# A transformer block on one core: within an attention step the value products come first, then the max product, then the scores

**Profile.** The page is one execution under the profiler, slowest core; times in us unless marked ns, Lnnn a source line. Parts: engine busy times, 40 slices in busy tenths (PEclk is TensorE's granted clock), DMA queues, the critical chain, the costliest instruction groups (busy, mean ns, idle before and its releaser), DMA issues. The chain is left out here.

```text
span 1967.5 us, 55165 instructions
## 1 busy us (share of the span) xinstructions
PE 1915.5 (97%) x21382; PEld 1182.7 (60%) x21382; DVE 1233.3 (63%) x3283; ACT 937.3 (48%) x1997; POOL 1423.1 (72%) x1627
## 2 busy tenths in 40 slices
PE   4999999999999999999999999999999999999999
PEld 3566666666666666666666666666654444444444
DVE  7787588668768866876886688577736563122221
ACT  4465556556565565665565556556732212120110
POOL 1799999999999999999999999999950002131221
PEclk6999999999999999999999999999999999999999
DMA  6342252254215224422522332244146520000000
GB/s 212 68 80 40 47 101 55 48 85 74 60 33 120 50 50 76 80 50 46 106 50 45 65 68 47 45 83 106 37 147 220 213 86 1 22 0 21 5 16 22
DMA packets 301812, 136.79 MB, mean 70 GB/s; under 512 B 248576, under 2 KB 285696, under 8 KB 300032
## 3 DMA queue, kind: packets, MB, share of 16 engines
q1 hardware_dynamic: 301568, 133.43, 30.3%
HBM read 49.48 MB, written 25.17 MB: 38 GB/s over the span
## 5 line engine op out<-in xcount | busy, mean ns | idle before, releaser
L816 POOL TENSOR_TENSOR pl<-p 128x512 f16<-128x512 f32 (+3 forms) x1280 | 1137.7, 919 | 38.7 <-ACT p L655 35.6
L655 ACT ACTIVATE p<-a_ps 128x512 f32<-128x512 f32 (+3 forms) x1280 | 677.4, 532 | 552.9 <-PE a_ps L588 331.1
L731 DVE TENSOR_REDUCE mpart<-a_ps 128x1 f32<-128x512 f32 x768 | 508.5, 685 | 130.9 <-PE a_ps L572 126.4
L604 PE MATMUL a_ps<-v,p 128*128 128x65 f16 x4352 | 527.7, 193 | 6.1 <-POOL pl L816 5.6
L606 PE MATMUL a_ps<-v,p 128*128 128x64 f16 x4352 | 530.2, 194 | 0.0
L608 PE MATMUL a_ps<-v,pl 128*128 128x65 f16 x4352 | 527.0, 192 | 0.0
L604 PEld LDWEIGHTS a_ps<-v,p 128*128 128x128 bf16 x4352 | 412.5, 97 | 109.5 <-issue 7.6
L606 PEld LDWEIGHTS a_ps<-v,p 128*128 128x128 bf16 x4352 | 405.9, 97 | 108.1
L588 PE MATMUL a_ps<-q_lm,k_h 128*128 128x512 f16 (+3 forms) x1280 | 444.4, 347 | 0.0
L587 PE MATMUL a_ps<-q_hh,k_hl 128*128 128x512 f16 (+3 forms) x1280 | 443.5, 347 | 0.0
L572 PE MATMUL a_ps<-k_hl,q_hh 128*128 128x512 f16 (+3 forms) x1280 | 428.8, 348 | 8.6 <-issue 4.6
(11 more groups left out here) (101 smaller groups left out, 2278.0 us busy)
## 6 DMA issues: line engine op xcount, KB each, us to landing
yh<-attn_scratch SPq DMA_DIRECT2D x32, 512.0 KB, 4.5
raw<-ffn_t SPq DMA_DIRECT2D x12, 1024.0 KB, 5.1
attn_scratch<-o_turn SPq DMA_DIRECT2D x32, 256.0 KB, 3.0
attn_scratch<-o_turn_late SPq DMA_DIRECT2D x32, 256.0 KB, 3.1
wraw<-w_in_t SPq DMA_DIRECT2D x8, 768.0 KB, 5.1
resid_scratch<-raw SPq DMA_DIRECT2D x4, 1024.0 KB, 4.4
raw<-w_out_t SPq DMA_DIRECT2D x16, 256.0 KB, 3.7
x<-resid_scratch SPq DMA_DIRECT2D x4, 1024.0 KB, 8.2
```

The source lines that it names most:

```text
L604: nc.tensor.matmul(o, weights, v[:, par, j, 0:VU], start=(j == 0 and t == 0), stop=False, skip_group_check=True)
L655: nc.scalar.activation(p32[:, i % RING, r * P:CHUNK], sbank(i)[:, r * P:CHUNK], ACT.Exp, scale=SCALE).then_inc(exp_done, 1)
L731: nc.vector.reduce_max(mpart[:, u % 2, t, kk:kk + 1], bank, AX.X).then_inc(maxs_used, 1)
L816: nc.gpsimd.tensor_tensor(pl[:, i % RING, cols], p32[:, i % RING, cols], p_high[:, i % RING, cols], ALU.subtract).then_inc(low_ready, 1)
```

**Timings so far.**

| | before |
|---|---|
| median time | 1968.36 us |
| profiled execution, its time / its span | 1969.3 us / 1967.5 us |
| TensorE busy | 1915.5 us (97%) |
| GpSimd busy | 1423.1 us (72%) |
| VectorE busy / ScalarE busy | 1233.3 us / 937.3 us |
| low parts (L816, GpSimd) | 1280, 1137.7 us |
| exponentials (L655, ScalarE) | 1280, 677.4 us |
| stretch 250 to 430 us, one group long: TensorE / GpSimd busy | 177.90 us / 171.72 us of 180 |
| stretch 790 to 970 us: TensorE / GpSimd busy | 179.06 us / 172.41 us of 180 |

**Computes.**

```python
y = x * rsqrt(mean(x * x) + RMS_EPS) * rms_w
y = einsum('bsm,cm->bsc', y, w_in)        # q: 32 x 64, k: 8 x 64, v: 8 x 64
q, k = _rope(q), _rope(k)
qk = einsum('bghsd,bgxpd->bghsp', q, k) * DQK ** (-0.5)
qk = where(causal, qk, -inf)
attn = softmax(qk, axis=-1)
o = einsum('bghsp,bgxpd->bghsd', attn, v)
y = einsum('bsc,mc->bsm', o, w_out)
```

**Modification.** Within a slot of TensorE's loop the value products of the step five back come first, then the first max product, then the scores; before, the order was scores, max product, value products. The projection, the further max products and the value products that start a unit come behind these, as before. Nothing changes on the other engines, or behind the loop.

```diff
                 for step, job, pieces in part:
-                    if step is not None and step >= HEAD:
-                        scores(step)
-                    for piece in pieces[:1]:
-                        max_piece(*piece)
                     used = step - PV_LAG if step is not None else -1
                     starts_unit = used in FIRST_STEP
                     if used >= 0 and not starts_unit:
                         values(used)
+                    for piece in pieces[:1]:
+                        max_piece(*piece)
+                    if step is not None and step >= HEAD:
+                        scores(step)
                     if job:
                         project(*job[1:])
                     for piece in pieces[1:]:
```

**Outcome.** Run time went up by 1.1%.

The changed kernel takes 1992.24 us (median of four runs, 1990.98 to 1992.83), the kernel before 1969.95 us in the same comparison (four runs, 1967.94 to 1972.57): a ratio of 1.0114, with a 95% interval of 1.0101 to 1.0126. It is slower by about 22 us. The profiled spans are 1991.0 and 1967.5 us.

The account below looks back on a forecast made before the run. TensorE was taken as the limit in attention, GpSimd close behind. Seven group-end waits growing 0.58 us each add 4.1 us, less some tenths where max products cover exponentials, giving 1972.0 us, range 1967.5 to 1978.

Parts of the forecast that it names:

- What bounds the kernel, and that only waits can change: In attention, TensorE is the limit with GpSimd close behind; no instruction added or removed, so only waits can act.
- The shift: Within a step, scores come 0.58 us later and in-group value products 0.65 us earlier; slack shrinks by about 1.2 us.
- The group's end: GpSimd's busy run ends 0.58 us later; seven waits for low parts grow from 0.6 to about 1.2 us, 4.1 us together.
- Inside the group I expect hardly a new wait.: Mid-group value products: hardly a new wait; step 154's would find their low part done a tenth or two of a microsecond before.
- The way to the other side: GpSimd's backlog absorbs the shift, group-start exponential waits go; time near 1967 us, no slower; no separate chance given.

**Why the prediction was wrong.**

**The main cause.** I predicted 1972.0 us and at most 1978; the changed kernel took 1992.24 us. It became 22 us slower because the value products inside each group now wait for GpSimd's low parts. Slack is here the time from the end of a step's low part to the start of its value products; a group has 160 steps. The value products of a step moved 0.65 us forward in TensorE's stream and its scores 0.58 us back, and where GpSimd runs behind, about 1.0 us of slack went (2.07 to 1.04 us at step 98). At steps 66, 67, 106 and 124 of a group the kernel before had 0.3 to 0.5 us to spare, and at 68 none. The waits ahead of value products rose from 9.6 to 32.0 us, which is 22.4 of the 25.0 us by which all of TensorE's waits grew in the two traces. Three changes of the kernels bear on it. With the old order kept and the value products a step nearer to their scores, the kernel took 2006.45 us, with nearly the same waits at the same steps: nearness is enough, the new order is not needed. With the new order and the value products a step farther away, these waits fell to 12.2 us, though the kernel still took 1985.7 us, as waits for transfers came in their place. With GpSimd's low parts cut to at most 256 columns, they fell to 2.7 us and the two orders came within 8.9 us of each other (1972.44 and 1963.52 us).

**What bounds the kernel, and that only waits can change.** I had TensorE as the limit and no work added. Right: no piece changed its cost, and the 25.0 us of added waits cover the 24.3 us by which TensorE's stretch of attention grew.

**The shift.** I put the scores 0.58 us later and the value products 0.65 us earlier, a loss of slack of about 1.2 us. At steps 56 to 58 it was 1.23 us, at step 98 1.03 us. Right in kind and nearly in size.

**The group's end.** I expected GpSimd's busy run to begin and to end 0.58 us later, and each wait behind it to grow by as much, seven times, 4.1 us in all. By the starts it grew from 0.75 to 1.12 us, 0.37 us each, 2.6 us in seven. The mechanism was right, the term mis-sized. I had GpSimd busy without a gap from 898.36 us on; the records show it idle once more, for 0.135 us to 923.13 us, ahead of the low part of step 145, a gap too short for the timeline to print. The slot of step 145 holds no max product, so its scores moved back by the value products alone, 0.37 us. From the start of these scores to the value products that wait at the end, the way over GpSimd takes 18.18 us in both kernels (read in the fifth group), while TensorE's own work between fell from 17.43 to 17.06 us. With the max product alone put ahead of the scores, this wait did not grow (0.76 us).

**"Inside the group I expect hardly a new wait."** This step failed, and it is nearly the whole miss: the waits ahead of value products grew by 22.4 us, by 2.6 us at the ends and by 19.8 us elsewhere. I had one place in hand, step 154, and that one did hold: its slack fell from 0.92 to 0.33 us and it does not wait. But I read the other places off the list of waits of the kernel before, which had almost none in mid-group, and took this for room. A list of waits shows where slack is used up, not how little is left elsewhere. Set against a loss of slack of 1.2 us, which I had worked out, every value product with less than that would have had to be looked up, and steps 66, 67, 106 and 124, with 0.43 to 0.61 us, were in the same trace. They and step 68 bring about 2.0 us per group, against the 0.37 us of the end. Not every step with little slack pays: in the fifth group 33 steps had less than 1.2 us, and steps 69 to 81 are among them and wait in neither kernel, because the wait just ahead, at 66 to 68, has already held TensorE back. A cluster pays about once, the slack that was lost less what it had to spare: 1.0 less 0.46 us at 124, where 0.56 us was measured, and 1.0 less nothing at 66 to 68, where the waits grew by 1.06 us.

**The way to the other side.** The strongest rival that I named was that GpSimd's backlog takes up the shift, the wait at the group's end does not grow, and the time ends near 1967 us. It did not happen: that wait grew by 0.37 us, and the waits ahead of scores, which were to go, grew by 1.7 us.

**What stays open.** The time does not follow the low parts alone. With GpSimd's low parts cut short, the new order still is 8.9 us slower, while the max products wait 9.3 us more. So the low parts account for 22.4 us in the trace of the changed kernel, but relieving GpSimd gave back only about 13 of the 22 us between the orders. In all four runs with the max product ahead of the scores the max products wait 20 to 26 us, but in the changed kernel itself only 12.7. At one place the traces say why: the first max product after a group's start waits for the transposed keys, which land 15.25 us after the last projection in the changed kernel and 15.12 us after it with short low parts, and the 1.13 us of waits for low parts that went in between came back as 0.88 us of waiting for the keys. Over seven groups that is 6 of the 9.3 us by which the max products' waits grew there, from 12.7 to 22.0 us. For the rest no run or trace shows it, and why the keys land later in the new order than in the old (15.12 and 14.65 us, each with short low parts) stays open.

**What to carry to other kernels.**

Before moving a consumer nearer to its producers, take the slack of every instance, not the list of waits: a kernel can show no wait at a place and still have only 0.3 us to spare. Where a producer runs behind, find the last moment at which it had caught up: here, what moved at that moment (0.37 us) set the growth of the wait at the group's end. Turn a loop's order round as a ring: "values, max, scores" with a lag of five is "scores, values, max" with a lag of four, and much of its price can be looked for by the lag alone. Much, not all: here the old order with a lag of four also brought the first value products of a unit forward, and they paid 14.7 us of their own. When one wait is taken away, look at which comes next before counting it as gained: here the max products' waits rose from 12.7 to 22.0 us as the value products' fell from 32.0 to 2.7 us.

**What the runs showed of the hardware.**

GpSimd's low part of a full step takes 1.04 us, but in each of seven groups the low parts of steps 60, 63, 66 and 68 take 1.35 to 1.44 us, in both kernels. Each of these four begins while VectorE's L721 is at work, which reads two tensors from SBUF and itself takes 0.61 to 1.44 us for the same 384 columns. In the fence of the cluster above, L721 runs from 855.66 to 857.10. The low part of step 65 began just before it and ends at 856.68, after its usual 1.04 us, and L721 ends 0.42 us behind it; the low part of step 66 begins within L721, at 856.65, and takes 1.35 us, to 858.0. The Trainium skill says in SBUF — State Buffer, section Who interferes with whom, that a VectorE instruction with two SBUF inputs contends with a GpSimd instruction that reads SBUF, that the ports they share are an exclusive lock, and that the order of issue decides who blocks; the trace agrees, as the one that began later is the one that is stretched. The four delays come to about 1.3 us (0.31, 0.31, 0.31 and 0.40) just ahead of the waits at 66 to 68. They are in both kernels, so they bear on how little slack there was, not on what the change took; no run leaves them out.

I had also not expected the idle column to hide so much: for the value products of the changed kernel it gives TensorE 17.8 us, while the starts give 32.0.
